# A selective-scan block on one core: the last first-layer feed-forward matmul as its own step, ScalarE's transfers issued by SyncE, final states kept by ScalarE

## What was changed

There are three parts. (1) The fourth matmul of `fc1`, which waits for the first GELU, becomes the step `fc1_last` at slot 23 (fc1 stays at slot 20), and `fc2` moves from slot 24 to 26. (2) The transfers that ScalarE issued (`load_x`, `shift`, `bc_store`) are issued by SyncE between its loads of B and C, at slots of their own. (3) The copy of the final states to `init` moves from GpSimd's `product` to a step `carry` of ScalarE, two slots behind the scan; ScalarE also copies the flag. VectorE's scan waits for both readers of its state buffer.

```diff
-LEAD_DRV, LEAD_EXP, LAG = 1, 6, 4
+LEAD_DRV, LEAD_EXP, LAG, LAG_INIT = 1, 6, 4, 2
 DBANKS, DU_BANK, Y_BANK, W_BANK, V_BANK = 3, 3, 4, 5, 7
 
-F_Z, F_ZC, F_CONV, F_SILU, F_BC, F_BCC, F_STORE, F_DT, F_ABS, F_E, F_LN = 0, 1, 2, 7, 8, 9, 10, 10, 11, 12, 13
+F_Z, F_ZC, F_CONV, F_SILU, F_BC, F_BCC, F_DT, F_ABS, F_E, F_LN = 0, 1, 2, 7, 8, 9, 10, 11, 12, 13
 F_X1, F_X2, F_DTS = 12, 15, 18
 B_YZ, B_OUTP, B_YMC, B_YVAR, B_YRSTD, B_YN = LAG + 1, 9, 10, 11, 13, 19
-B_FC1, B_GELU, B_FC2, B_XI, B_XK = 20, 22, 24, 28, 29
-U_LOADX, U_HAT, U_MEAN, U_CEN, U_SQ, U_VAR, U_RSTD, U_XG, U_XN, U_SHIFT = 0, 3, 4, 5, 6, 7, 8, 12, 14, 15
+B_FC1, B_GELU, B_FC1L, B_FC2, B_XI, B_XK = 20, 22, 23, 26, 28, 29
+U_HAT, U_MEAN, U_CEN, U_SQ, U_VAR, U_RSTD, U_XG, U_XN = 3, 4, 5, 6, 7, 8, 12, 14
 U_XG1, U_WOUT, U_FIN, U_RES = 29, 29, 31, 1
+S_LOADX, S_STORE, S_SHIFT = 0, 22, (28, 40)
...
+            def load_x(u):
+                wait(sp, u_xg, NJ * u)
+                sp.sem_inc(q_turn, 1)
+                sp.dma_start(xl[:, :].rearrange("p (a j t) -> p a j t", a=1, j=NJ),
+                              x1s[bass.ds(u, 1)].rearrange("u p j t -> p u j t")).then_inc(u_xl, 16)
+
+            def shift(u, j):
+
+                sp.wait_ge(u_xn, u * NJ + (j + 1))
+                for c in range(2):
+                    own, other = slice(c * DM, c * DM + DM), slice((1 - c) * DM, (1 - c) * DM + DM)
+                    sp.dma_start(xn[other, j, c, 1:3 + T], xn[own, j, c, 0:2 + T]).then_inc(u_shift[j], 16)
+
+            def bc_store(u, j):
+
+                s = 2 * u + j
+                sp.wait_ge(p_bcc, s + 1)
+                sp.dma_start(bcd[j].rearrange("c w n t -> (c w n) t"), bct[:, :]).then_inc(p_bcst, 16)
+
             whole = 2 * NQ // RGRP
             late = whole * 3 // 4
 
+            def beside(u, g):
+
+                slot = g * RGRP
+                if exists(u + 1):
+                    if slot == S_LOADX:
+                        load_x(u + 1)
+                    for j in range(NJ):
+                        if slot == S_SHIFT[j]:
+                            shift(u + 1, j)
+                for j in range(2):
+                    fu, fj = next_of(u, j)
+                    if slot == j * NQ + S_STORE and exists(fu):
+                        bc_store(fu, fj)
+
             def turn(b, t, v):
                 load_res(v)
-                for g in range(late):
+                for g in range(whole):
                     load_bc(v + 1, g)
-                store_out(b, t, v)
-                for g in range(late, whole):
-                    load_bc(v + 1, g)
-
+                    beside(v + 1, g)
+                    if g == late:
+                        store_out(b, t, v)
+
+            load_x(0)
+            shift(0, 0)
+            bc_store(0, 0)
+            shift(0, 1)
             for g in range(whole):
                 load_bc(0, g)
+                beside(0, g)
             with sp.Fori(0, NB - 1) as b:
                 with sp.Fori(0, UPB) as t:
                     turn(b, t, sp.snap(b * UPB + t))
-            with sp.Fori(0, UPB - 1) as t:
+            with sp.Fori(0, UPB - 2) as t:
                 turn(NB - 1, t, sp.snap(t + (NB - 1) * UPB))
+            turn(NB - 1, UPB - 2, NU - 2)
             load_res(NU - 1)
             store_out(NB - 1, UPB - 1, NU - 1)
             sp.wait_ge(u_out, 16 * (NU + 1))
...
-            def keep_flag(u):
-
-                wait(pool, q_prod, u * (2 * NQ))
-                pool.sem_inc(s_keep, 1)
-                pool.tensor_copy(keepc[:, :], keep[:, bass.ds(u, 1)]).then_inc(s_keep, 1)
-                pool.wait_ge(s_keep, 2 * u + 2)
-
             def product(u, q):
                 g = u * (2 * NQ) + q
                 r = q % DEEP
                 pool.wait_ge(q_scan, g + 1)
-                if q % 2 == 1:
-                    pool.tensor_tensor(init[:, q - 1:q + 1], hst[:, r - 1:r + 1, T - 1:T].rearrange("p r a -> p (r a)"),
-                                       keepc[:, :].to_broadcast([P, 2]), ALU.mult)
...
-            def bc_store(u, j):
-
-                s = 2 * u + j
-                act.wait_ge(p_bcc, s + 1)
-                wait(act, q_prod, NQ * (s - 1))
-                act.dma_start(bcd[j].rearrange("c w n t -> (c w n) t"), bct[:, :]).then_inc(p_bcst, 16)
...
+            def carry(u, q):
+
+                g = u * (2 * NQ) + q
+                r = q % DEEP
+                if q == 1:
+                    wait(act, q_init, u * NQ)
+                    act.activation(keepc[:, :], keep[:, bass.ds(u, 1)], ACT.Copy).then_inc(s_keep, 1)
+                    act.wait_ge(s_keep, u + 1)
+                act.wait_ge(q_scan, g + 1)
+                act.activation(init[:, q - 1:q + 1], hst[:, r - 1:r + 1, T - 1:T].rearrange("p r a -> p (r a)"),
+                               ACT.Copy, scale=keepc[:, :]).then_inc(q_init, 1)
+
             def emit(u):
                 for j in range(2):
                     fu, fj = next_of(u, j)
                     bu, bj = last_of(u, j)
                     for s in range(NQ):
+                        du, q = split_slot(j * NQ + s - LAG_INIT)
+                        if q % 2 == 1 and exists(u + du):
+                            carry(u + du, q)
...
-                for h, c, dst in ((0, 0, W[0]), (0, 1, W[1]), (1, 0, V), (1, 1, W[0])):
-                    if h * c:
-                        pe.wait_ge(p_g1, s + 1)
+                for h, c, dst in ((0, 0, W[0]), (0, 1, W[1]), (1, 0, V)):
                     ins = pe.matmul(dst, wfc1[c * DM:(c + 1) * DM, h * P:(h + 1) * P], yn[c * DM:(c + 1) * DM, :],
                                     start=True, stop=True)
                     if c:
                         ins.then_inc(p_f1, 1)
+
+            def fc1_last(u, j):
+                pe.wait_ge(p_g1, 2 * u + j + 1)
+                pe.matmul(W[0], wfc1[DM:P, P:2 * P], yn[DM:P, :], start=True, stop=True).then_inc(p_f1, 1)
...
-                            for step, at in ((out_proj, B_OUTP), (y_var, B_YVAR), (fc1, B_FC1), (fc2, B_FC2)):
+                            for step, at in ((out_proj, B_OUTP), (y_var, B_YVAR), (fc1, B_FC1), (fc1_last, B_FC1L), (fc2, B_FC2)):
...
-                if q % 2 == 0 and not (isinstance(u, int) and u == 0 and q < DEEP):
-                    dve.wait_ge(q_prod, g - (DEEP - 2))
+                if not (isinstance(u, int) and u == 0 and q < DEEP):
+                    dve.wait_ge(q_prod, g - (DEEP - 1))
+                    if q % 2 == 0:
+                        dve.wait_ge(q_init, u * NQ + (q - DEEP) // 2 + 1)
```

More of the change, by code:

```diff
@@ L213, in build @@
         q_exp, q_drv, q_scan = sem("q_decay_ready"), sem("q_drive_ready"), sem("q_scanned")
-        q_prod, q_sum, q_du = sem("q_product_ready"), sem("q_summed"), sem("q_du_ready")
+        q_prod, q_sum, q_du, q_init = sem("q_product_ready"), sem("q_summed"), sem("q_du_ready"), sem("q_state_kept")
         u_xl, u_hat, u_mean, u_cen = sem("u_x_loaded"), sem("u_hat"), sem("u_mean"), sem("u_centred")
@@ L412, in emit @@
             def emit(u):
-                if exists(u):
-                    keep_flag(u)
                 for j in range(2):
@@ L470, in _ @@
             act.preload_act_table_set(EXP_LN)
[L472 to L475, removed]
             def norm_hat(u):
@@ L499, in history @@
                     return
-                act.wait_ge(s_keep, 2 * u)
                 for c in range(2):
@@ L513, in norm_out @@
                 ins.then_inc(u_xn, 1)
[L515 to L520, removed]
             W2 = PS[:, W_BANK:W_BANK + 2, :].rearrange("p a t -> p (a t)")
@@ L631, in emit @@
                             for step, at in ((z_copy, F_ZC), (silus, F_SILU), (dt_abs, F_ABS), (dt_exp, F_E),
-                                             (dt_log, F_LN), (bc_copy, F_BCC), (bc_store, F_STORE)):
+                                             (dt_log, F_LN), (bc_copy, F_BCC)):
                                 if s == at:
@@ L639, in emit @@
                         if j == 0 and exists(u + 1):
-                            for step, at in ((load_x, U_LOADX), (norm_hat, U_HAT), (norm_sq, U_SQ), (norm_rstd, U_RSTD)):
+                            for step, at in ((norm_hat, U_HAT), (norm_sq, U_SQ), (norm_rstd, U_RSTD)):
                                 if s == at:
@@ L646, in emit @@
                                 norm_out(u + 1, 0)
-                            if s == U_SHIFT:
-                                shift(u + 1, 0)
                         if s == B_XK and exists(fu):
@@ L655, in emit @@
                                 norm_out(u + 1, 1)
-                            if s == U_XG1 + 2 and exists(u + 1):
-                                shift(u + 1, 1)
                             if s == U_FIN and exists(u - 1):
```

## The computation

```python
def mamba(x, ...):
    xc, z = split(x @ W_in.T)                 # 64 -> 2 x 128
    xc = silu(causal_conv4(xc) + b_conv)
    x_dbl = xc @ W_xproj.T
    dt = softplus(x_dbl[..., :RK] @ W_dt.T + b_dt)
    Bm, Cm = x_dbl[..., RK:RK + 16], x_dbl[..., RK + 16:]
    a = exp(dt[..., None] * A)                # A = -exp(A_log), 16 states
    bx = dt[..., None] * Bm[:, :, None, :] * xc[..., None]
    # per position: h = a * h + b;  y = sum_n h * c
    y = scan(a, bx, Cm) + xc * D_par
    return (y * silu(z)) @ W_outp.T

x_norm = layernorm(x_flat, g_norm, b_norm)
xs = four chunks of x_norm
ym = mamba(xs, ...)
yn = gelu(layernorm(ym, g_norm1, b_norm1) @ W_fc1.T + b_fc1) @ W_fc2.T + b_fc2
out = x + silu(batchnorm(W_out applied to (yn + skip_scale * xs)))
```

## Baseline

| | before |
|---|---|
| median of three runs | 18,109.97 us |
| the profiled execution, its time | 18,081.22 us |
| its span | 18,079.6 us |
| TensorE matmul busy | 14,730.2 us (81%) |
| VectorE busy | 17,290.4 us (96%) |
| ScalarE busy | 12,172.7 us (67%) |
| GpSimd busy | 13,384.5 us (74%) |
| granted TensorE clock, mean | 0.896 |
| DMA, mean | 266 GB/s |

### One profiled run, no edit

How to read it: one execution, slowest core, us unless ns; L and a number is a source line. 1 busy time by engine, 2 the same in 40 slices (tenths; PEclk the granted TensorE clock), 3 DMA queues, 4 the chain that set the end, 5 groups by cost and what they waited for, 6 DMA issues and landing times.

```text
span 18079.6 us, 195402 instructions
## 1 busy us (share of the span) xinstructions
PE 14730.2 (81%) x32306; PEld 5519.8 (31%) x32306; DVE 17290.4 (96%) x19618; ACT 12172.7 (67%) x16084; POOL 13384.5 (74%) x14289
## 2 busy tenths in 40 slices
PE   1777888888888888888888888888888888888888
PEld 0332333333333333333333333333333333333332
DVE  8888999999999999999999999999999999999999
ACT  0113777777777777777777777777777777777776
POOL 0002888888888888888888888888888888888887
PEclk9898888898889888888888889888888888899988
DMA  4324888888888888888888888888888888888887
GB/s 173 113 109 153 281 282 278 282 280 283 280 283 282 282 282 281 279 279 280 280 281 280 283 278 284 278 282 282 281 280 281 282 281 280 279 284 283 285 277 259
DMA packets 1353745, 4807.92 MB, mean 266 GB/s; under 512 B 157016, under 2 KB 157536, under 8 KB 1337312
## 3 DMA queue, kind: packets, MB, share of 16 engines
q1 hardware_dynamic: 1256416, 4572.24, 74.7%
q10 hardware_dynamic: 79872, 168.09, 2.9%
q0 software_dynamic: 17408, 67.11, 1.0%
HBM read 4571.69 MB, written 167.77 MB: 262 GB/s over the span
## 4 chain that ended last, share of the span: by engine, by line
DVE 26%; issue 24%; ACT 21%; PE 16%; POOL 10%; DVEq 1%; ACTq 1%; DMA 1%; POOLq 0%; SPq 0%
DVE arena L1093 14%; ACT arena L619 8%; PE PS L829 7%; POOL arena L383 7%; DVE arena L1022 4%; DVE PS L1084 3%; PE PS L817 2%; PE PS L800 2%; POOL rlu L389 2%; PE PS L826 2%; ACT wlog L559 2%; PE PS L809 1%; ACT vab L557 1%; ACT L589 1%; ACT arena L589 1%
## 5 line engine op out<-in xcount | busy, mean ns | idle before, releaser
L383 POOL TENSOR_TENSOR arena<-arena 128x512 f32<-128x512 f32 x8192 | 10509.8, 1289 | 1343.3 <-DVE arena L1093 920.3
L1093 DVE TENSOR_TENSOR_SCAN arena<-arena,init,PS 128x512 f32<-128x512 f32 x8192 | 10446.4, 1275 | 0.2
L829 PE MATMUL PS<-arena,ident 128*128 128x512 f32 x16384 | 8185.1, 633 | 581.5 <-POOL arena L383 581.4
L619 ACT ACTIVATE arena<-dt,aneg 128x512 f32<-128x512 f32 x8192 | 5489.8, 713 | 1242.0 <-DVE arena L1093 1146.2
L1084 DVE TENSOR_TENSOR PS<-arena,PS 128x512 f32<-128x512 f32 x8192 | 5580.8, 681 | 114.6 <-DVE PS L1060 105.4
L829 PEld LDWEIGHTS PS<-arena,ident 128*128 128x128 f32 x16384 | 3172.1, 202 | 5507.5 <-issue 3740.5
L800 PE MATMUL PS<-yn,wfc 64*128 64x512 f32 x2048 | 1328.8, 975 | 1543.4 <-ACT arena L589 865.9
L377 POOL TENSOR_TENSOR init<-arena,keepc 128x2 f32<-128x2 f32 x4096 | 915.3, 223 | 1132.9 <-DVE arena L1093 1128.9
L356 POOL DMA_DIRECT2D x_scratch<-arena x64 | 48.4, 756 | 1577.1 <-DVEq L1026 1542.9
L716 PE MATMUL PS<-arena,dgw 128*128 128x512 f32 x2048 | 936.9, 618 | 316.6 <-DVE dgw L1008 169.7
L826 PE MATMUL PS<-xc,dgd 128*128 128x512 f32 x1024 | 896.5, 972 | 364.8 <-DVE yz L1101 364.8
(11 more groups left out here) (152 smaller groups left out, 13246.3 us busy)
## 6 DMA issues: line engine op xcount, KB each, us to landing
arena<-bc_scratch SPq DMA_DIRECT2D x8192, 512.0 KB, 5.0
xn<-xn ACTq DMA_DIRECT2D x512, 128.5 KB, 4.0
arena<-in_x SPq DMA_DIRECT2D x64, 1024.0 KB, 4.7
x_scratch<-arena POOLq DMA_DIRECT2D x64, 1024.0 KB, 4.6
xl<-x_scratch ACTq DMA_DIRECT2D x128, 512.0 KB, 7.1
arena<-x_scratch SPq DMA_DIRECT2D x128, 512.0 KB, 5.6
out_y<-fin SPq DMA_DIRECT2D x128, 512.0 KB, 6.0
arena<-in_x SPq DMA_DIRECT2D x48, 1152.0 KB, 5.0
```

Of the source, the lines that this page charges most:

```text
L383: pool.tensor_tensor(prod[:, r, :], hst[:, r, :], crep[:, q % RING, :], ALU.mult).then_inc(q_prod, 1)
L619: act.activation(decay[:, q % DEEP, :], dt[:, j, c * T:(c + 1) * T], ACT.Exp, scale=aneg[:, n:n + 1]).then_inc(q_exp, 1)
L829: pe.matmul(PS[:, Y_BANK, :], ident[:, :], prod[:, q % DEEP, :], start=False, stop=(n == NS - 1), skip_group_check=True).then_inc(q_sum, 1)
L1093: dve.tensor_tensor_scan(hst[:, q % DEEP, :], decay[:, q % DEEP, :], PS[:, drive_bank(q), :], init[:, q:q + 1], ALU.mult, ALU.add).then_in ...
```

## Expected

VectorE was taken to set the pace. Per unit 3.5 us removed less 1.5 added left 2.0 saved; times 128, 256 us, giving 17,855 us, range 17,640 to 18,080 us.

## Measured

The kernel now needs 2.2% more time.

The changed kernel takes 18,499.93 us (median of four runs, 18,485.58 to 18,504.57) against 18,107.08 us before: a ratio of 1.0215, with a 95% interval of 1.0197 to 1.0232. It is 393 us slower. Forecast were 17,855 us.

The account below looks back on a forecast made before the run.

Parts of the forecast that it names:

- the list of what the change adds: Carry copies move 0.2 us per two slots from GpSimd to ScalarE; VectorE loses about 1.5 us per unit.
- The carry on ScalarE: At slot 15 of the first half, scan 20 waits for the carry behind norm_out; VectorE loses about 1.5 us per unit.
- The removed wait: VectorE's mix_in wait for the second feed-forward matmul, in a unit's first half, goes: 3.5 us per unit, 448 us over 128.
- SyncE's transfers: Transfers moved from ScalarE to SyncE: SyncE's have slots to spare, so no cost was entered in the sum.
- The forecast for a carry that is never late: If ScalarE's carry never holds up VectorE's scans, the kernel takes 17,660 us.
- The strongest way to slower: ScalarE late in both halves, carry stalls VectorE 2.5 us in each: 5.0 against 3.5, about 18,300 us; slower overall 0.12.

Follow-up runs that it names:

- one kernel whose loop stood a second time: The changed kernel with 82 increments of an unused semaphore ahead of VectorE's scan stage, otherwise the same: 18,765.39 us, ratio 1.0367.

## Afterwards

### Why the prediction was wrong

The prediction said 17,855 us, by 3.5 us per unit removed at a wait for the second feed-forward matmul and 1.5 us added by copies of the final states, the carry, on ScalarE. The measured 18,499.93 us lie outside its range and on the other side of the kernel before.

**The main cause: VectorE's unit loop no longer turned for free.** Each unit VectorE, the limiting engine, stood 4.3 us on average (3.4 to 5.6 us) at the loop's branch, waiting for no semaphore but for its own instructions. The interval from a unit's last scan to the next unit's first went from 1.91 to 6.14 us. The loop has 126 passes and so 125 turns, and 4.23 us at each are 529 us, more than the whole loss of 393 us. The proof is in two kernels that change nothing but where the loop lies. The kernel before with 79 idle instructions ahead of its stage, executed once, went from 18,101.65 to 18,685.25 us; the changed kernel with 89 of them went from 18,499.93 to 17,878.23 us. The instruction queue carried 39 and 43 packets where the loop turned freely and 666 where it didn't, five per unit.

**How it came.** The scan's wait for the carry has a value of its own in each second slot, and each such value takes a register instruction. VectorE's loop grew from 338 instructions to 373, 33 of the 35 being register writes, and it began 28 instructions later. The packets have 8,192 bytes. One comes at the stall, one right behind it, and the other three at about the 89th, 216th and 350th instruction of the loop, 127 and 134 apart. Where the blocks of 128 end was read from one kernel whose loop stood a second time, five instructions on. By that count, in all eight kernels run, a VectorE loop that lay in three blocks turned freely, and one that lay in four had five packets fetched at each pass. The freely turning kernel with 89 idle instructions was placed by this count before it ran. The loop before ran to 352 of 384 instructions of its three blocks, the changed one to 415. The Trainium skill (Runtime: NRT & Kernel Launch, Instruction fetch mechanics) says that an engine's instruction memory is refilled in blocks and that a taken branch to a target outside the blocks held stalls until it is fetched; the traces agree, with a median of 5.5 us from the branch to the loop's first instruction in the changed kernel against 0.3 us before. The Trainium skill has, in the same section, two blocks of 16 KiB, 256 instructions each. Here the packets had 8,192 bytes, and moving the changed loop by 127 instructions altered nothing, which two blocks of 256 wouldn't explain; the measurement decides. That the memory holds four such blocks, with one always fetched ahead, fits all eight kernels but was only inferred.

**The step that failed** is the list of what the change adds. It held 0.2 us of copies on ScalarE (they took 0.29 us each) and nothing for the waits themselves, which are no work and show in no busy time. What came with them, the stall at the loop's turn, measured 4.23 us per unit.

The trace before already had such a stall. Of its 39 packets, fifteen come in fives at and behind the three turns of VectorE's loop in layer 0. That loop has 393 instructions, behind 182 others, and lies in four blocks by the same count. VectorE's timeline at the first of these turns:

```profile
689.77 0.87 DVE L1008 TENSOR_SCALAR dgw<-ident,w 128x128 f32<-128x128 f32 x4 [3.03 <-issue]
```

The few packets of the unit stage meant that its loop turned freely. They did not say how much room was left, which was 32 instructions.

**The carry on ScalarE**, expected to hold VectorE 1.5 us per unit before scan 20 of the first half, was mis-sized. The wait stands just there, but the interval before that scan grew by 0.40 us in the changed kernel and by 0.01 us with 89 idle instructions ahead of the same loop. All scans together waited 50.4 us for the carry with the stall, and 3.0 us without. A unit took 131.26 us with the stall and 126.30 us without, so beside its 4.23 us the stall brings 0.73 us per unit in other slots along, about half of it at the carry's.

**The removed wait** of the second feed-forward matmul was named rightly and sized too large. The stretch of 1,000 us that was read had 3.5 us per unit; over 14,000 us it is 2.7. The blocked totals were its cause, as the kernel with nothing but the last first-layer matmul as its own step shows: the wait fell from 298.9 to 59.5 us in 14,000 and the kernel to 17,881.66 us, 220 us less, half of the 448 us forecast for this term. The interval that held the wait gave back 2.9 us per unit, and other slots took back 0.8 us at VectorE's next scaling (xhat), 0.1 us of it a wait for ScalarE and most of the rest a longer run of xhat itself, and 0.6 us as the same wait in the second half.

**SyncE's transfers** were put down at nothing. All three parts with 89 idle instructions ahead of the loop take 17,878.23 us and the first part alone 17,881.66 us, so the second and third part together are worth nothing measurable once the stall is gone. That they were nothing each wasn't separated. That the 17,855 us of the forecast lie near 17,878 us is luck: a gain sized 0.6 us per unit too large, a loss at the carry sized 1.5 too large, and 1.2 us at xhat's slot that the forecast didn't have. The forecast for a carry that is never late, 17,660 us, missed by those 1.2 us and the 0.6 us too: that kernel's scans waited 3.0 us in all for the carry.

**The strongest way to slower** that was named, a carry 2.5 us late in both halves, isn't what happened: no kernel that was run lost more than 0.4 us per unit in the slot where it is due.

### What to carry to other kernels

When a change adds waits with values of their own, or any instruction, to a long loop on the limiting engine, count that engine's instructions in the loop and not only its work, and look at the instruction queue in the profile of before and after: a few packets per pass, with idle time put down to "issue" at the loop's first instruction, are the sign. Then a control kernel with idle instructions ahead of the loop tells whether the place is the cause, if their number isn't near a block's length (89 of them changed the time here, 127 didn't), and until that is done the change itself hasn't been judged: this one is 1.3% faster or 2.2% slower by 89 instructions that do nothing. A wait that disappears is worth what the next wait behind it leaves, here 1.6 us of 2.9.

### What the runs showed of the hardware

- A turn of VectorE's unit loop takes 0.3 us from the branch to the loop's first instruction when the loop turns freely, and 4.9 to 7.1 us (median 5.5) when its first block has to be fetched; the packet starts 3.0 to 5.3 us after the branch (median 3.6).
- In layer 0, where the DMA engines were busy 31% of the time and not 80%, the same refetch took 2.8 to 3.6 us at three turns, with the packet 1.0 to 1.9 us after the branch. That the load on the DMA engines is the reason wasn't tested.
- With the loop's first instruction five ahead of a block's end, the second block was missing too, and the limiting engine stood twice: 8.49 us over the turn against 6.14 us, and 18,765.39 us against 18,499.93 us.
- On ScalarE, which has slack here, five packets per pass cost less: with VectorE's waits written so that its loop has 340 instructions, and ScalarE's loop grown to 290, the kernel took 18,075.59 us, with stalls of up to 5.2 us on ScalarE. Its distance to 17,878.23 us was not split up by a run. VectorE waited 76.0 us in 14,000 early in the unit, behind ScalarE's stall, which it did in no other kernel, and no wait for GpSimd's products shows in its trace.
